# Two graph attention layers on one core: the second layer's first masks made in gaps at the first layer's end, and beta added in the first layer by GpSimd

## The chip, the core and the metric

The kernel runs on one core of one Trainium2 chip, in one launch. The metric is the device time of that launch in microseconds (us). A core has engines that each work through a queue of their own and wait for each other by semaphores: TensorE (PE in the profile; its weight loads are PEld), VectorE (DVE), ScalarE (ACT), GpSimd (POOL), and SyncE (SP), which here only issues DMAs. Tensors lie in on-chip SBUF; TensorE writes to PSUM.

## The reference, cut to what matters

x is 4096 x 128 in f32, adj is 4096 x 4096 in int32 with about two ones a row. Both layers have the form x + layer(relu(x - mean) / std), with a mean and deviation for each row.

```
# layer 0, one head
H = h @ W_fc + b_fc;  s_src = H @ w_att[:128];  s_dst = H @ w_att[128:]
alpha = softmax(where(adj > 0, s_src[:, None] + s_dst[None, :] + b_att, -1e9), axis=1)
x1 = x + alpha @ H
# layer 1, four heads of 32
g = (relu(layernorm(x1)) @ W).reshape(N, 4, 32)
e = leaky_relu(g.a1[:, None] + g.a2[None, :], slope 0.2), masked by adj, softmax for each head
o = (attn @ g).reshape(N, 128)
out = x1 + gamma * layernorm(o) + beta
```

## The kernel before

The 4096 rows are 32 blocks of 128. Work in the first layer goes by s (or t), two blocks at a time, so NT = 16 steps.

**First layer.** SP loads 1 MB quarters of adjacency rows into `stage`. DVE (`compare`, L809) and ACT (L611) turn them into fp8 masks, PE transposes them (`turn`, L1302), and ACT stores them as adjT (`keep`, L603). PE multiplies them with v0, the softmax numerators (`aggregate`, L1344). Three steps later the results of step s come through the epilogue: on DVE `step_sum` (L896) to `step_statistics`, which add the layer's result to the x rows in `xb` (`step_rows`, L927; `step_lone_rows`, L935) to give x1, then `center_rows` (L962) and `center_rstd`. The deviation is on ACT (L671), `flip` (L1280) transposes on PE, ACT copies hT (L678), `project` (L1286) multiplies by the second layer's weights, and ACT writes hx (L688, semaphore h1_made). SP stores the x1 rows to DRAM (L439) and loads the x rows of a later step into the same xb buffer (L445). GpSimd adds up hx into `colsum` (L527).

**The turn.** When all of hx is there, DVE takes maxima of the scores (L1010), PE spreads them (L1399, L1403), DVE makes t_a (L1025) for the column exponentials and four more operations (L1027 to L1037) for the row ones; ACT computes both exponentials (L730, L735). nsj (L1013) are the negated scores, against which row scores are compared. Row scores come out of hx by `flatten_si`, a transposition (L1361), a copy (`copy_si`, L700), DRAM (L467) and a 1 MB broadcast to `srow` (L461), in halves g = 0, 1.

**Second layer.** Four heads by two halves of the rows are eight passes, each over 16 units of 256 columns. The mask of a unit has two parts p. ACT compares srow with nsj for both (L717), or, where the unit is in DVE_UNITS (1, 3, 5, 7, 9 to 13, 15), ACT only the first and DVE the second (`compare_second`, L1052). DVE ands it with adjT (`keep_near`, L1061, semaphore q_made). PE multiplies it with v1 (near, L1421). Then the unit becomes its complement within adjT, by an adding DMA of GpSimd (L546) or by DVE for units 1, 3, 14, 15 (`flip_far`, L1070), and PE multiplies it with the other half of v1 (far). Eight slots hold the units: 0 and 1 lie over the first layer's third stage quarter, 2 and 3 over the fourth, 4 and 5 over its masks. v1 are rows of hx times exponentials, in three bf16 terms; the first quarter of it is made by DVE in two halves (`half_quarter`, L1128 to L1134), others by `v1_product` (L379, L381), ACT (L400, L405) and DVE (L388, L393).

**End.** After the last pass DVE sums the banks (`sums`, L1082), finishes the head (`fin_*`, L1097 to L1122), and takes statistics of the second half's 16 blocks (L1206, `mean_variance`, L328 to L336). ACT makes the deviation (L759) and normalises blocks (L763). The output goes by eight groups of four blocks. Gamma and x1 are applied on GpSimd (L582, L585), by DVE from raw rows (L1247, L1254), or by DVE from ACT's rows (L1260, L1263). Beforehand GpSimd adds beta to all eight groups of reloaded x1 (L576). Each engine's order is its program order; no scheduler moves anything.

## Time and profile before

| | us |
|---|---|
| median of 3 runs (705.6 to 706.58) | 706.22 |
| the profiled execution | 705.43 |
| its span, first to last instruction | 703.6 |
| PE busy | 615.2 (87%) |
| DVE busy | 562.0 (80%) |
| ACT busy | 498.0 (71%) |
| POOL busy | 151.5 (22%) |

The span lies inside the profiled execution's time, with 1.8 us around it. Busy shares are averages over stages with different limits; which engine ends a stage is read from the chain of waits and the timeline. Mean TensorE clock is 0.966 of full speed. A row of the timeline merges instructions of one line that follow each other: its second number is from the first one's start to the last one's end, or their summed time where they lie apart, and x is their count. The square bracket is the time for which the engine was idle before it, and who ended that.

### The profile page before, as it was taken

How to read it: one execution, taken by the hardware profiler on the slowest of the kernel's cores; microseconds unless marked ns; L12 is line 12 of the kernel's file. 1: busy time of each engine (PE TensorE's matmuls, PEld its weight loads, DVE VectorE, ACT ScalarE, POOL GpSimd, SP SyncE). 2: the span in 40 equal slices, each digit the busy share in tenths (PEclk: the TensorE clock that was granted, in tenths of full speed). 3: DMA queues.
4: the chain of work that ended last, by engine and by line, in shares of the span. 5: the costliest groups of instructions: out<-in, count | busy, mean ns of one | idle time of the engine just before them, and what ended most of it. 6: DMA issues, size and time to landing. Idle time of an engine off the chain costs nothing.

```text
span 703.6 us, 22794 instructions
## 1 busy us (share of the span) xinstructions
PE 615.2 (87%) x9998; PEld 531.7 (76%) x9998; DVE 562.0 (80%) x949; ACT 498.0 (71%) x439; POOL 151.5 (22%) x184
## 2 busy tenths in 40 slices
PE   0899999999999964899998999998999998999920
PEld 0775666666666644899998998997998988989920
DVE  5884666565565448988989989989989989999798
ACT  1783655645545419999799897898997997988601
POOL 0000010010000010232222223222322322322285
PEclk9999999999999985999999999999999999999975
DMA  7883799998998221894895786866858947958713
GB/s 234 326 296 136 271 369 363 349 356 347 369 363 310 106 77 62 152 176 120 167 175 130 143 153 158 166 161 122 159 144 152 180 123 144 192 126 167 138 61 119
DMA packets 34784, 138.31 MB, mean 197 GB/s; under 512 B 3841, under 2 KB 12929, under 8 KB 25217
## 3 DMA queue, kind: packets, MB, share of 16 engines
q0 software_dynamic: 13824, 50.34, 37.9%
q1 hardware_dynamic: 20000, 86.19, 32.5%
q8 instruction: 79, 1.29, 0.7%
q10 hardware_dynamic: 864, 0.36, 0.2%
q14 instruction: 17, 0.13, 0.1%
HBM read 82.28 MB, written 4.26 MB: 123 GB/s over the span
## 4 chain that ended last, share of the span: by engine, by line
PE 61%; DVE 30%; ACT 3%; issue 3%; DMA 1%; SPq 0%; DVEq 0%; ACTq 0%
PE ps L1421 31%; PE ps L1344 24%; DVE arena_a L1061 5%; DVE arena_a L1052 4%; DVE arena_b L1082 4%; PE ps L1302 4%; DVE arena_a L1070 3%; PE ps L1286 2%; ACT arena_a L717 2%; DMA arena_b<-in_x_dram 1%; DVE arena_b L1061 1%; DVE arena_b L1097 1%; DVE arena_b L1070 1%; DVE hx L1247 1%; DVE cent_hT L1206 1%
## 5 line engine op out<-in xcount | busy, mean ns | idle before, releaser
L1421 PE MATMUL ps<-arena_b,arena_a 128*128 128x99 bf16 x6144 | 293.5, 208 | 22.4 <-DVE arena_a L1061 12.4
L1421 PEld LDWEIGHTS ps<-arena_b,arena_a 128*128 128x128 fp8e4 x6144 | 280.4, 98 | 29.4 <-DVE arena_a L1061 14.9
L717 ACT ACTIVATE arena_a<-arena_a,nsj 128x2048 int8<-128x2048 f32 x128 | 245.6, 1992 | 20.7 <-PE ps L1421 19.4
L1344 PE MATMUL ps<-arena_b,adjT 128*128 128x388 bf16 x1024 | 174.4, 327 | 1.5 <-DVE arena_b L863 1.5
L1344 PEld LDWEIGHTS ps<-arena_b,adjT 128*128 128x128 fp8e4 x1024 | 99.0, 97 | 67.8 <-issue 1.8
L1061 DVE TENSOR_TENSOR arena_a<-arena_a,adjT 128x1024 uint32<-128x1024 uint32 x96 | 115.9, 1219 | 12.4 <-ACT arena_a L717 5.6
L603 ACT ACTIVATE adjT<-ps 128x1024 uint16<-128x1024 uint16 x64 | 62.3, 1018 | 74.1 <-PE ps L1302 74.0
L546 POOL DMA_DIRECT2D arena_a<-adjT x80 | 76.6, 957 | 155.5 <-PE ps L1421 155.5
L1421 PE MATMUL ps<-arena_b 128*128 128x99 bf16 x2048 | 100.5, 207 | 5.1 <-DVE arena_b L1061 4.6
L1421 PEld LDWEIGHTS ps<-arena_b 128*128 128x128 fp8e4 x2048 | 93.9, 97 | 6.3 <-DVE arena_b L1061 6.3
L717 ACT ACTIVATE arena_b<-arena_a,nsj 128x2048 int8<-128x2048 f32 x48 | 92.5, 1992 | 0.8 <-PE ps L1421 0.8
L809 DVE TENSOR_SCALAR arena_a<-arena_a 128x2048 fp8e4<-128x2048 int32 x48 | 58.6, 1221 | 35.4 <-DMA arena_a<-in_adj_dram 35.0
L1052 DVE TENSOR_SCALAR arena_a<-arena_a,nsj 128x2048 int8<-128x2048 f32 x64 | 82.5, 1289 | 0.0
L527 POOL TENSOR_TENSOR bd<-bd,hx 128x128 f32<-128x128 f32 x32 | 14.8, 461 | 248.9 <-ACT hx L688 244.6
L611 ACT ACTIVATE arena_a<-arena_a,columns 128x2048 fp8e4<-128x2048 int32 x16 | 32.0, 2003 | 19.8 <-DMA arena_a<-in_adj_dram 19.8
L1061 DVE TENSOR_TENSOR arena_b<-arena_b,adjT 128x1024 uint32<-128x1024 uint32 x32 | 39.1, 1221 | 2.0 <-DVE arena_b L1052 0.5
L1302 PEld LDWEIGHTS ps<-ident_h,arena_a 128*128 128x128 f16 x512 | 31.4, 98 | 5.5 <-DVE arena_a L809 1.4
L1302 PE MATMUL ps<-ident_h,arena_a 128*128 128x128 f16 x512 | 34.3, 219 | 1.1 <-ACT adjT L603 1.1
L1082 DVE TENSOR_REDUCE arena_b<-ps 128x132 f32<-128x396 f32 x64 | 31.2, 557 | 2.0 <-PE ps L1421 2.0
L1070 DVE TENSOR_TENSOR arena_b<-arena_b,adjT 128x1024 uint32<-128x1024 uint32 x16 | 19.6, 1225 | 16.5 <-PE ps L1421 16.5
L955 DVE RECIPROCAL rstd<-std 128x2 f32<-128x2 f32 x16 | 2.7, 166 | 33.3 <-ACT std L671 33.3
L546 POOL DMA_DIRECT2D arena_b<-adjT x16 | 15.2, 949 | 61.6 <-PE ps L1421 61.6
(154 smaller groups left out, 456.8 us busy)
## 6 DMA issues: line engine op xcount, KB each, us to landing
arena_a<-in_adj_dram SPq DMA_DIRECT2D x64, 1024.0 KB, 7.3
arena_a<-adjT POOLq DMA_DIRECT2D x80, 512.0 KB, 6.1
arena_a<-si_rows SPq DMA_DIRECT2D x8, 1024.0 KB, 4.6
arena_b<-adjT POOLq DMA_DIRECT2D x16, 512.0 KB, 4.8
arena_b<-in_x_dram SPq DMA_DIRECT2D x4, 512.0 KB, 7.3
arena_b<-in_x_dram SPq DMA_DIRECT2D x16, 128.0 KB, 5.1
x_rows<-arena_b SPq DMA_DIRECT2D x16, 128.0 KB, 2.7
arena_a<-x_rows SPq DMA_DIRECT2D x2, 1024.0 KB, 5.1
```

The costliest lines, as they stand in the source:

```text
L546: pool.dma_start(unit_u16[slot(u)], adj_word[:, n, g * HALF:(g + 1) * HALF], accum_op=ALU.add).then_inc(rest_in[slot(u)], 16)
L603: nc.scalar.activation(to, of, ACT.Copy, scale=KEEP, bias=KEEP_HALVES if q else KEEP_SIGNS).then_inc(adj_kept, 1)
L611: nc.scalar.activation(mask[0], stage[0], ACT.Sign, bias=neg_half[:, :], saturate=False).then_inc(masked_act, 1)
L717: last = nc.scalar.activation(unit_i8[slot(u)][:, :, p], srow[g], ACT.Sign, scale=-1.0, bias=nsj[:, h, jj * 4 + 2 * k + p:jj * 4 + 2 * k + ...
L809: nc.vector.tensor_scalar(mask[q], stage[q], 0.0, -0.5, ALU.is_gt, ALU.add, saturate=False).then_inc(masked, 1)
L1052: nc.vector.tensor_scalar(unit_i8[slot(u)][:, :, 1], srow[g], nsj[:, h, j:j + 1], float(ONE), ALU.is_gt, ALU.mult).then_inc(cmp_dve, 1)
L1061: nc.vector.tensor_tensor(unit_u32[slot(u)], unit_u32[slot(u)], adjacency(g, jj, k), ALU.bitwise_and).then_inc(q_made, 1)
L1070: nc.vector.tensor_tensor(unit_u32[slot(u)], unit_u32[slot(u)], adjacency(g, n // 2, n % 2), ALU.bitwise_xor).then_inc(rest_made, 1)
L1082: nc.vector.tensor_reduce(res[:, 2 * n:2 * n + 2].rearrange("p a b c -> p (a b) c"), ps_acc[:, n, 0:4 * W1].rearrange("p (a s c) -> p a c ...
L1302: last = nc.tensor.transpose(ps_words[hf][:, a * P:(a + 1) * P], mask_words[q][:, a * P:(a + 1) * P], ident_h[:, :])
L1344: last = nc.tensor.matmul(ps_l0[s % 2][B % 2], adj_f8[:, J // 2, B * P:(B + 1) * P, J % 2], v0[:, J, :], start=(J == 0), stop=(J == NB - 1))
L1421: return nc.tensor.matmul(ps_acc[:, n // 2, at:at + W1], unit_f8[slot(u)][:, n * P:(n + 1) * P, p], v1[:, group].rearrange("q s c -> q (s ...
```

## The change

**Turn.** Units 0 to 3 and part of 4 of the first pass are compared and anded while the last steps of the first layer run. For that the row scores of half 0 are flattened and turned at step 14, and nsj of the first 16 blocks is made after step 12. The load of ScalarE's exponential table is put ahead of the last h1 rows by a small Exp. The row exponents, which no mask needs, stand behind the first quarter of v1.

**x1 and beta.** GpSimd adds beta to the x1 rows in xb, stores them and loads the next x rows, all in its own queue; SP keeps the adjacency alone.

**End.** DVE does groups 0, 1 ahead of `sums`, GpSimd only 2 and 3 (before: 0 to 3 and 7), DVE 4 from raw rows (before 4, 5) and 5 to 7 from ACT's rows (before 6). No beta is added there.

```diff
 gpsimd:
+            def keep_rows(s):
+
+                v = s % 2
+                pool.wait_ge(cent_made, NT + s + 1)
+                nc.gpsimd.tensor_tensor(xb[:, v], xb[:, v], bet[:, :].unsqueeze(1).to_broadcast([P, 2, D]), ALU.add)\
+                    .then_inc(x1_beta, 1)
+                pool.wait_ge(x1_beta, s + 1)
+                pool.dma_start(x1_dram[:, s], flat(xb[:, v])).then_inc(x1_stored[v], 16)
+                if s + 2 < NT:
+                    pool.wait_ge(x1_stored[v], 16 * (s // 2 + 1))
+                    pool.dma_start(flat(xb[:, v]), x_v[:, s + 2]).then_inc(xb_in[v], 16)
+
+            pool.wait_ge(beta_in, 16)
+            for s in range(2):
+                pool.dma_start(flat(xb[:, s]), x_v[:, s]).then_inc(xb_in[s], 16)
+            for s in range(NT):
+                keep_rows(s)
+                pool.wait_ge(h1_made, 2 * s + 2)
+                for B in (2 * s, 2 * s + 1):
+                    nc.gpsimd.tensor_tensor(colsum[:, :], colsum[:, :], row(hx, B, slice(0, D)), ALU.add)\
+                        .then_inc(colsum_steps, 1)
+                    pool.wait_ge(colsum_steps, B + 2)
...
-            pool.wait_ge(gb_in, 32)
-            for n in range(NOG):
-                if n % (NOG // 2) == 0:
-                    pool.wait_ge(o_x1[n // (NOG // 2)], 16)
-                nc.gpsimd.tensor_tensor(o_x1_rows(n), o_x1_rows(n),
-                                        bet[:, :].unsqueeze(1).to_broadcast([P, OG, D]), ALU.add)\
-                    .then_inc(o_xbeta, 1)
-            pool.wait_ge(o_xbeta, NOG)
-            for k, n in enumerate((*range(NOG // 2), *POOL_GROUPS)):
-                pool.wait_ge(o_norm, k + 1)
+            pool.wait_ge(gb_in, 16)
+            pool.wait_ge(o_x1[0], 16)
+            pool.wait_ge(bank_read, 2 * HEADS * BANKS + 1)
+            for k, n in enumerate(POOL_GROUPS):
+                pool.wait_ge(o_norm, n + 1)
 scalar:
-            body(NT, NT % 2, False, True, False)
-            copy_si(0)
-            for t in range(NT + 1, NT + 3):
-                body(t, t % 2, False, True, False)
...
+            deviation0(NT - 3)
+            act.wait_ge(q_made, 2)
             act.wait_ge(srow_in[0], 16)
-            compare_unit(0, 0, 0, 0)
+            act.wait_ge(masked, NT * len(DVE_Q))
+            compare_unit(0, 0, 0)
+            turned_rows(NT - 3)
+            deviation0(NT - 2)
+            compare_unit(0, 0, 1)
+            compare_unit(0, 0, 2)
+            projected_rows(NT - 3)
+            turned_rows(NT - 2)
+            projected_rows(NT - 2)
+            compare_unit(0, 0, 3)
+            deviation0(NT - 1)
+            turned_rows(NT - 1)
+            nc.scalar.activation(columns[:, 6:7], eps[:, :], ACT.Exp).then_inc(exp_table, 1)
+            projected_rows(NT - 1)
+            act.wait_ge(transposed, 4 * NT)
+            compare_block(0, 0, 4, 0)
             act.wait_ge(bexp_in, 1)
...
             copy_si(1)
+            compare_block(0, 0, 4, 1).then_inc(cmp_act, 1)
...
-            compare_unit(0, 0, 0, 1)
+            act.wait_ge(nsj_late, 1)
...
+                        if (h, g, jj) == (HEADS - 1, 1, PAIRS - 1):
+                            deviation(0)
 vector:
+            for half in range(2, NT // 2):
+                take(half * 2, 0, True, True, True, half)
+                if half == NT // 2 - 2:
+                    flatten_si(0)
+                    thresholds(slice(0, GB)).then_inc(q_made, 2)
+                take(half * 2 + 1, 1, True, True, True, half)
             take(NT, 0, False, True, True, NT // 2)
+            dve.wait_ge(q_made, 2)
+            dve.wait_ge(srow_in[0], 16)
+            dve.wait_ge(masked, NT * len(DVE_Q))
+            compare_second(0, 0, 0, 1)
+            keep_near(0, 0, 0, 0)
+            keep_near(0, 0, 0, 1)
             take(NT + 1, 1, False, True, True, NT // 2)
             take(NT + 2, 0, False, False, True, NT // 2 + 1)
+            keep_near(0, 0, 1, 0)
+            compare_second(0, 0, 1, 1)
...
             def first_quarter():
+                dve.wait_ge(x1_beta, NT)
...
                     first_quarter()
+                    second_half()
+                    row_exponents()
...
+            scales(0)
             flip_far(H, 1, NU - 2)
             flip_far(H, 1, NU - 1)
+            dve.wait_ge(gb_in, 16)
+            dve.wait_ge(o_x1[0], 16)
+            for k, n in enumerate(FIRST_GROUPS):
+                dve.wait_ge(o_norm, n + 1)
+                scaled_rows(n)
+                finished_rows(n, k + 1)
             sums(H, 1)
             fin_factors(H, 1)
             fin_both(H, 1)
...
-            dve.wait_ge(gb_in, 32)
-            dve.wait_ge(o_xbeta, NOG)
+            dve.wait_ge(o_x1[1], 16)
 tensor:
                 if s >= 0:
                     flip(NT + s, 0, lambda k: cent[:, k, :], NT + s)
-                if t == NT:
-                    project_rows(s)
-                    turn_si(0)
                 if 2 < t <= NT:
                     aggregate(2 * t - 1)
                 if t < NT:
                     turn(2 * t + 1)
-                if s >= 0 and t != NT:
+                if s >= 0:
                     project_rows(s)
                 if t < NT:
```

ScalarE's queue at the turn, before: the deviation, the hT copy and the h1 rows of steps 13, 14 and 15 (L671, L678, L688), then masks (L717).

```order
L671 ACTIVATE std<-mv,columns 128x2
L678 ACTIVATE cent_hT<-ps 128x256
L688 ACTIVATE hx<-ps,rstd 128x136 x2
L700 ACTIVATE arena_d<-ps 64x128
L671 ACTIVATE std<-mv,columns 128x2
L678 ACTIVATE cent_hT<-ps 128x256
L688 ACTIVATE hx<-ps,rstd 128x136 x2
L671 ACTIVATE std<-mv,columns 128x2
L678 ACTIVATE cent_hT<-ps 128x256
L688 ACTIVATE hx<-ps,rstd 128x136 x2
L717 ACTIVATE arena_a<-arena_a,nsj 128x2048 x2
L730 ACT_TABLE_LOAD
```

And now; L719, L723 and L729 are the same three kinds of work, L694 is a comparison for a mask, L747 the table and the small Exp.

```order
L719 ACTIVATE std<-mv,columns 128x2
L694 ACTIVATE arena_a<-arena_a,nsj 128x2048 x2
L723 ACTIVATE cent_hT<-ps 128x256
L719 ACTIVATE std<-mv,columns 128x2
L694 ACTIVATE arena_a<-arena_a,nsj 128x2048 x3
L729 ACTIVATE hx<-ps,rstd 128x136 x2
L723 ACTIVATE cent_hT<-ps 128x256
L729 ACTIVATE hx<-ps,rstd 128x136 x2
L694 ACTIVATE arena_a<-arena_a,nsj 128x2048
L719 ACTIVATE std<-mv,columns 128x2
L723 ACTIVATE cent_hT<-ps 128x256
L747 ACT_TABLE_LOAD
```

Six comparisons now stand between the small operations of the last three steps, and the table load stands ahead of the last h1 rows (L729).

VectorE's queue behind t_a (L1025), before: row exponents, the copy of the column sums (L1040), the first mask (L1061), the first half quarter (L379 to L1134), the second part of unit 1 (L1052) and its mask.

```order
L1027 TENSOR_TENSOR cent_hT<-hx,max 128x128
L1031 SCALAR_TENSOR_TENSOR arena_b<-cent_hT 128x128
L1034 SCALAR_TENSOR_TENSOR cent_hT<-cent_hT,arena_b 128x128
L1037 TENSOR_TENSOR cent_hT<-cent_hT,arena_b 128x128
L1040 COPY hsum<-ps 128x4x32
L1061 TENSOR_TENSOR arena_a<-arena_a,adjT 128x1024
L379 COPY late<-bd 128x16
L381 TENSOR_TENSOR late<-hx,bd 128x16x32
L1128 CAST arena_b<-late 128x8x33
L1130 TENSOR_TENSOR late<-late,arena_b 128x264
L1132 CAST arena_b<-late 128x8x33
L1134 TENSOR_TENSOR arena_b<-late,arena_b 128x8x33
```

And now, behind t_a (L1088 now): the copy, the late thresholds (L1054), then v1.

```order
L1091 COPY hsum<-ps 128x4x32
L1054 TENSOR_SCALAR nsj<-hx 128x4x16
L383 COPY late<-bd 128x16
L385 TENSOR_TENSOR late<-hx,bd 128x16x32
L1174 CAST arena_b<-late 128x8x33
L1176 TENSOR_TENSOR late<-late,arena_b 128x264
L1178 CAST arena_b<-late 128x8x33
L1180 TENSOR_TENSOR arena_b<-late,arena_b 128x8x33
L1174 CAST arena_b<-late 128x8x33
L1176 TENSOR_TENSOR late<-late,arena_b 128x264
L1178 CAST arena_b<-late 128x8x33
L1180 TENSOR_TENSOR arena_b<-late,arena_b 128x8x33
```

Row exponents and masks are gone from ahead of and between the half quarters; the exponents (L1098 to L1108) follow behind them.

GpSimd's queue at the end, before: `rows_for_lone` (L555), eight additions of beta (L576) and five groups.

```order
L555 TENSOR_TENSOR spare<-lone,hsum 128x512
L576 TENSOR_TENSOR arena_a<-arena_a,late 128x512 x8
L582 TENSOR_TENSOR hx<-hx,late 128x4x128
L585 TENSOR_TENSOR arena_a<-hx,arena_a 128x512
L582 TENSOR_TENSOR hx<-hx,late 128x4x128
L585 TENSOR_TENSOR arena_a<-hx,arena_a 128x512
L582 TENSOR_TENSOR hx<-hx,late 128x4x128
L585 TENSOR_TENSOR arena_a<-hx,arena_a 128x512
```

And now, from the last adding DMAs (L539):

```order
L539 DMA arena_a<-adjT 128x2048 x6
L548 TENSOR_TENSOR spare<-lone,hsum 128x512
L570 TENSOR_TENSOR hx<-hx,late 128x4x128
L573 TENSOR_TENSOR arena_a<-hx,arena_a 128x512
L570 TENSOR_TENSOR hx<-hx,late 128x4x128
L573 TENSOR_TENSOR arena_a<-hx,arena_a 128x512
```

Eight additions of beta and three groups are gone from it.

## Rows read from the trace of the kernel before

**Rows 1.** Windows: stretch; busy us of PE, PEld, DVE, ACT, POOL; clock; DMA.
```profile
205.00:218.00 13.00, 13.00 (x103) 8.63 (x102) 7.54 (x21) 6.65 (x10) 0.91 (x2) 1.00 0.89 331
```

**Rows 2.** The chain that ended last, merged: start us, us, what.
```profile
249.02 0.23 PE ps L1280 x2
...
250.61 5.30 PE ps L1344 x32
...
258.09 0.62 DVE arena_b L927 x2
...
292.52 28.74 PE ps L1421 x640
```

**Rows 3.** Timeline, the turn between the layers: start, us, engine, line.
```profile
245.14 0.31 ACT L671 ACTIVATE std<-mv,columns 128x2 f32<-128x2 f32 x1
...
245.61 0.45 POOL L527 TENSOR_TENSOR bd<-bd,hx 128x128 f32<-128x128 f32 x1 [11.93 <-ACT hx L688]
...
264.12 0.38 DVE L1010 TENSOR_REDUCE max<-hx 128x4 f32<-128x128 f32 x1 [3.19 <-ACT hx L688]
...
266.65 0.39 DVE L1025 TENSOR_TENSOR cent_hT<-hx,max 128x128 f32<-128x128 f32 x1
...
268.02 0.29 DVE L1037 TENSOR_TENSOR cent_hT<-cent_hT,arena_b 128x128 f32<-128x128 f32 x1
...
269.09 1.28 ACT L730 ACT_TABLE_LOAD   x1
...
270.93 0.18 DVE L379 COPY late<-bd 128x16 f32<-128x16 f32 x1 [0.53 <-ACT bd L730]
...
273.21 1.28 DVE L1052 TENSOR_SCALAR arena_a<-arena_a,nsj 128x2048 int8<-128x2048 f32 x1
...
276.08 7.89 PE L1421 MATMUL ps<-arena_b,arena_a 128*128 128x99 bf16 x128 [8.62 <-DVE arena_b L1128]
...
286.22 5.78 ACT L717 ACTIVATE arena_b<-arena_a,nsj 128x2048 int8<-128x2048 f32 x3
...
291.24 1.22 DVE L1061 TENSOR_TENSOR arena_b<-arena_b,adjT 128x1024 uint32<-128x1024 uint32 x1
```

**Rows 4.** Transfers by line: queue, count, KB, median us to landing.
```profile
arena_b<-in_x_dram SPq DMA_DIRECT2D x16, 128.0 KB, 5.1
x_rows<-arena_b SPq DMA_DIRECT2D x16, 128.0 KB, 2.7
```

**Rows 5.** Page, costliest groups: shapes, count, busy us, mean ns, idle.
```profile
L546 POOL DMA_DIRECT2D arena_a<-adjT x80 | 76.6, 957 | 155.5 <-PE ps L1421 155.5
```

**Rows 6.** Timeline, end of the kernel, columns as in rows 3.
```profile
669.89 3.91 DVE L1082 TENSOR_REDUCE arena_b<-ps 128x132 f32<-128x396 f32 x8 [2.05 <-PE ps L1421]
...
671.57 12.18 POOL L576 TENSOR_TENSOR arena_a<-arena_a,late 128x512 f32<-128x512 f32 x8
...
675.20 1.65 DVE L1102 TENSOR_TENSOR arena_b<-arena_b 128x528 f32<-128x528 f32 x1
...
681.44 3.19 DVE L1206 BATCH_NORM_STATS2 cent_hT<-hx 128x6 f32<-128x128 f32 x16
...
687.76 0.18 DVE L336 SCALAR_TENSOR_TENSOR mv<-cent_hT,mv 128x16 f32<-128x16 f32 x1
...
689.01 5.37 DVE L1247 SCALAR_TENSOR_TENSOR hx<-hx,mv,late 128x128 f32<-128x128 f32 x4
...
689.13 3.19 ACT L763 ACTIVATE hx<-hx,fac,rstd 128x128 f32<-128x128 f32 x8 [0.85 <-DVE fac L1216]
...
698.61 1.14 DVE L1254 SCALAR_TENSOR_TENSOR arena_a<-hx,rstd,arena_a 128x128 f32<-128x128 f32 x4
...
700.38 0.69 DVE L1263 TENSOR_TENSOR arena_a<-hx,arena_a 128x512 f32<-128x512 f32 x1
```

**Rows 7.** Timeline, DVE lines of mean_variance while GpSimd computes nothing.
```profile
652.83 0.19 DVE L328 TENSOR_TENSOR cent_hT<-cent_hT 128x16 f32<-128x16 f32 x1
...
653.62 0.18 DVE L336 SCALAR_TENSOR_TENSOR mv<-cent_hT,mv 128x16 f32<-128x16 f32 x1
```

More of the change, by code:

```diff
@@ L689, in body, with deviation, compare_block, compare_unit @@
                                              scale=rstd[:, 2 * v + k:2 * v + k + 1]).then_inc(h1_made, 1)
+            def deviation(g):
+                blk = slice(g * GB, (g + 1) * GB)
+                act.wait_ge(o_aggr, 7 * (g + 1))
+                nc.scalar.activation(std[:, blk], mv[:, blk, 1], ACT.Sqrt, bias=eps[:, :]).then_inc(o_std, 1)
+            def compare_block(h, g, n, p):
+                u = (2 * h + g) * NU + n
+                return nc.scalar.activation(unit_i8[slot(u)][:, :, p], srow[g], ACT.Sign, scale=-1.0,
+                                            bias=nsj[:, h, 2 * n + p:2 * n + p + 1])
+            def compare_unit(h, g, n):
+                u = (2 * h + g) * NU + n
+                if user_before(u) is not None:
+                    act.wait_ge(rest_used, user_before(u) + 3)
+                if u == 6:
+                    for k in range(2):
+                        act.wait_ge(x1_stored[k], 16 * (NT // 2))
+                for p in range(1 if n in DVE_UNITS else 2):
+                    last = compare_block(h, g, n, p)
+                last.then_inc(cmp_act, 1)
             body(2, 0, True, False)
@@ L753, in _, with normalise @@
                             v1_high(act, *V1_HIGHS[at])
[L756 to L759 removed]
+            def normalise(g, groups):
                 act.wait_ge(o_bias_made, g + 1)
[L761 removed]
+                for n in groups:
                     for B in range(n * OG, (n + 1) * OG):
@@ L765, in _ @@
                     last.then_inc(o_norm, 1)
+            normalise(0, FIRST_GROUPS + POOL_GROUPS)
+            deviation(1)
+            normalise(1, SHARED_GROUPS)
         @block.vector
@@ L991, in _ @@
             take(3, 1, True, True, True, 1)
-            for half in range(2, NT // 2):
-                take(half * 2, 0, True, True, True, half)
-                take(half * 2 + 1, 1, True, True, True, half)
             def flatten_si(g):
```

224 lines of the change are left out of this document (106 added, 118 removed).

## The prediction

> **What bounds the kernel now.** I read the times first. The profiled execution took 705.43 us, 1.8 more than its span; it stands 0.8 under the median of the runs, 706.22. I make the sum on the profiled execution and lay the difference on the median.
>
> Busy time by stretches shows the first layer bound by PE: 13.00 of 13.0 us, DVE 7.54, ACT 6.65 [rows 1]. What is added there to DVE, ACT or GpSimd is free as long as nothing comes late for PE. The chain of waits has PE again for most of the second layer: each of the eight passes holds one unbroken run of 28.74 us, the first at 292.52 [rows 2]. The change leaves units, transfers and order inside the passes alone, so a pass that starts early should shift all behind it. Between lie two stretches in which PE is not the bound: from 255.9 (end of the last aggregate, 250.61 + 5.30 [rows 2]) to 292.5, and from 669.9 to the end [rows 6]. They are 36.6 and 33.7 us, and the change rewrites both.
>
> **The turn.** In the timeline the reader is to see a single file [rows 3]: hx complete at 264.1, t_a made at 266.65 + 0.39 = 267.0, table load at 269.09, the exponentials up to 270.9, DVE's first v1 operation at 270.93, PE starting at 276.08, the mask of unit 6 begun at 291.24. No idle time stands at the table load: ACT was in a comparison when t_a came. Three things are to be costed.
>
> (a) When hx is complete. PE now has its last aggregate ahead of project(13). The transposition before it ended at 249.25 and it began at 250.61 [rows 2], with the hT copy and the projection between. Without them the last `step_sum` comes about 1.1 us earlier (1.36 less PE's own switch of operation). On ACT, comparisons now stand between the small operations; one costs 5.78/3 = 1.93 us [rows 3]. From the end of the first deviation at 245.45 [rows 3] I lay them out, the small ones at 0.3 to 0.65: unit 0 to 249.3, hT(13), deviation, units 1 and 2 (three comparisons) to 255.9, h1(13) to 256.5, hT(14), h1(14) at about 258.3, unit 3 to 260.3, deviation and hT(15) to 261.0. With the table load of 1.28 [rows 3] it is 262.3, and h1(15) ends about 263.1, against 264.1. On DVE, masks at 1.22 and second parts at 1.28 [rows 3] fill the wait for h1(15) and end at about 263.3. GpSimd's work beside them may delay that. I take 0.6 us gained, from 0 to 1.0.
>
> (b) The table is there already, and ACT's half unit ends at 265.1. t_a comes at 266.4; the exponentials wait for the column sums on PE and run 266.9 to 267.4. DVE copies the sums, makes the late thresholds, and starts the product at 267.5, not 270.93: 3.4 us gained, the 0.6 of (a) within it.
>
> (c) From 270.93 to 291.24 [rows 3] DVE's queue held no wait worth naming, 20.3 us. Out of it go the masks of units 1 and 2 and the second parts of 1 and 3: 2 x 1.22 + 2 x 1.28 = 5.0. Into it come the row exponents, that ran from t_a's end at 267.0 to 268.3: 1.3 [rows 3]. 20.3 - 5.0 + 1.3 = 16.6, so unit 6 begins at 267.5 + 16.6 = 284.1 instead of 291.24: 7.1 us earlier. ACT ended unit 6's comparison at 286.22 + 3.86 = 290.1; its queue is shorter by the comparisons made early, but it now waits for DVE's remainder of v1. I get 283.3, 0.8 us before DVE wants it. PE starts at about 269.9; v1's second quarter still releases it at unit 4, as before.
>
> Turn: **7.1 us gained**, from 4 to 8. The low end is (a) giving nothing (0.6), ACT late by 1.5 and DVE slowed by GpSimd by 1.
>
> **A page against the row.** From the table load's start to DVE's product, which waits for the exponentials, it is 1.84 us [rows 3], 0.5 of it the exponentials themselves; so I count the load at its 1.28 and nothing idle behind it. The Trainium skill, "ScalarE: Activation LUTs", section What ACT_TABLE_LOAD costs, adds a drain of about 1.38 us to each switch of tables. By that rule the last h1 rows would come at 264.5 and the turn would gain 5.7 us. No such wait stands in this trace, so the row decides.
>
> **x1 and beta in the first layer.** GpSimd gets 16 additions of 256 columns and 30 DMA issues (two more loads at the start). `step_rows` on DVE waits for the x rows. For them GpSimd now does: column sums of an earlier step (1.5), the addition (0.65, between 0.45 for 128 columns [rows 3] and 1.5 for 512, 12.18/8 [rows 6]), the store and its landing (2.7), the load (5.1) [rows 4], and two issues at 0.96 [rows 5]: 11.9 us. In the steady state the timeline leaves 17 us for it, and the cost is nothing. The last one is tight: h1(12) is there at 245.6, when the column sums begin [rows 3], and `step_rows` of step 15, at 258.09 before [rows 2], would now come at 257.0: 11.4 us. At the medians it costs 0.5. But the adjacency is all loaded by then, the transfers should land sooner, and I put nothing. At the start GpSimd loads 256 KB beside the first adjacency: between 0 and 0.6 us (256 KB at the rate of 331 GB/s [rows 1] is 0.8, partly beside work); I take 0.2 lost. Port conflicts have DVE's 5.5 idle us in 13 [rows 1] as cover.
>
> **The end.** DVE waited 2.05 us before `sums` [rows 6]. Groups 0 and 1 cost 4 x 0.69 [rows 6] and gaps, 2.8, in that place, so `sums` start 0.8 later and end at 674.6. GpSimd now has four operations, not eight additions of beta (12.18 us [rows 6]) and ten more; at 1.3 each they run from 672.4 to about 677.8. What GpSimd's work does to DVE the rows show: mean_variance took 687.94 - 684.63 = 3.3 us at the end [rows 6] and 653.80 - 652.83 = 0.97 in a pass [rows 7]. From the end of `sums` to the statistics it was 681.44 - 673.80 = 7.6 us. Now the first two operations meet GpSimd and cost what they did, to 676.85: 3.1 [rows 6]. The four behind cost two tensor operations at 0.69 and two small ones at 0.19 [rows 6, 7], with gaps 1.9. That is 5.0, to 679.6. The statistics take 3.2 as before, to 682.8; mean_variance 1.0, to 683.8; deviation, reciprocal and bias 0.9, to 684.7, against 689.01 [rows 6].
>
> ACT then normalises twelve blocks at 3.19/8 = 0.40 [rows 6], to 689.5. DVE does group 4 in 2 x 1.14 and a gap, 2.35 (alone, as at 698.61; 5.37 for one half of it with GpSimd beside it [rows 6]), and three groups of 2 x 0.69 and gaps, 1.44 each: 684.7 + 2.35 + 4.3 = 691.4. Before, the last operation ended at 700.38 + 0.69 = 701.07 [rows 6]. **9.7 us gained.** Bounds: 8 if GpSimd's four operations stretch to meet three more of DVE's, 10.5 if they meet none. If DVE's wait before `sums` were not there, groups 0 and 1 would cost 2.8 and not 0.8.
>
> **Sum.** -7.1 + 0.2 - 9.7 = -16.6 us: 688.8 on 705.43, 689.6 on the median. I give 689.8.
>
> **Rivals.** (1) The early start is not passed on: ACT, which runs without a pause through the first pass, or one late input holds it, and 2 to 4 of the 7.1 us remain. For it speaks that no idle time stands before ACT's rows from 269 on; against it, that its queue is shorter by six and a half comparisons. 693 to 695; chance 0.17. (2) The end gives 3 us less, because `sums` wait behind groups 0 and 1 for ACT's rows or the reloaded x1, or because GpSimd stays beside DVE for longer: 693; 0.12. Both, 696: 0.04. (3) Slower: GpSimd's transfers bound the first layer. If each issue is held behind DVE's 1.2 us comparisons, the ring from h1 over the x rows to the next h1 passes its 17 us; it decides from 5 us more on. For a loss it must stretch each 13 us step by 16.6/13 steps = 1.3 us, so about 4 us more in three steps, 9 in all. The adding DMAs are issued in 0.96 us beside a busy DVE [rows 5], so I doubt it. 707 to 712; chance 0.03. A smaller form that costs 2 to 6 us, 692 to 696: 0.06. The Trainium skill, "SBUF — State Buffer", section "Who interferes with whom", bears on this one: descriptors of a DMA from GpSimd's queue are not written while DVE is in a two-port operation, which speaks against moving them there. (4) More gained, 684 to 687, if hx comes a full 1 us earlier and GpSimd meets nothing: 0.08. The forecast, 687 to 692: 0.50.
>
> **Range and chances.** 686.5 to 695.5 leaves out about 0.06 below and 0.1 above. Within 0.2% (1.4 us), about what a measurement of this kernel can tell from no change, only the near end of (3) would fall: same 0.01, slower 0.03, faster 0.96.
>
> **What would show it.** PE's first second-layer product at about 270; unit 6's mask at about 284; the table load ahead of the last h1 rows with nothing idle behind it; no wait of DVE for the x rows; mean_variance at 1 us at the end; 20.7 us from the start of `sums` (670.7) to the last DVE operation (691.4), where it was 31.2; all of it shifted by the turn. Wrong would be: PE idle in the first layer, a first pass that gives part of the turn back, group 4 in more than 2.5 us.

## The result

The changed kernel takes 689.78 us (median of 4 runs, 689.71 to 689.83), the kernel before 706.23 in the same comparison: a ratio of 0.9768, 95% interval 0.9751 to 0.9785. It is faster by 16.45 us. Its profiled execution took 689.83 us, 1.8 more than its span, and 15.6 less than that of before.

The page has the same picture as before, with GpSimd busier by 18 us:

```profile
span 688.0 us, 22436 instructions
PE 614.9 (89%) x9998; PEld 532.0 (77%) x9998; DVE 557.8 (81%) x950; ACT 499.3 (73%) x444; POOL 169.4 (25%) x218
```

**The turn**, in the timeline (start, us, engine, line, operation), answers to [rows 3]:

```profile
261.99 1.28 ACT L747 ACT_TABLE_LOAD   x1
263.40 0.64 ACT L729 ACTIVATE hx<-ps,rstd 128x136 f32<-128x136 f32 x2
264.13 0.38 DVE L1075 TENSOR_REDUCE max<-hx 128x4 f32<-128x128 f32 x1
266.59 0.39 DVE L1088 TENSOR_TENSOR cent_hT<-hx,max 128x128 f32<-128x128 f32 x1
267.50 0.52 ACT L758 ACTIVATE bd<-cent_hT 128x128 f32<-128x128 f32 x2 [1.56 <-PE ps L1477]
268.15 0.18 DVE L383 COPY late<-bd 128x16 f32<-128x16 f32 x1 [0.22 <-ACT bd L758]
270.62 7.62 PE L1489 MATMUL ps<-arena_b,arena_a 128*128 128x99 bf16 x128 [3.22 <-DVE arena_b L1180]
273.36 0.51 ACT L764 ACTIVATE arena_d<-cent_hT 128x128 f32<-128x128 f32 x2 [3.30 <-DVE cent_hT L1108]
284.87 1.22 DVE L931 TENSOR_TENSOR arena_b<-arena_b,adjT 128x1024 uint32<-128x1024 uint32 x1
290.26 1.23 DVE L931 TENSOR_TENSOR arena_a<-arena_a,adjT 128x1024 uint32<-128x1024 uint32 x1 [1.02 <-ACT arena_a L694]
```

The table load now stands ahead of the last rows of h, DVE's first product for v1 follows the exponentials at once, and unit 6's mask (284.87) is 6.37 us earlier. ACT, which had no pause here before, waits 3.30 us for the row exponents. PE's granted clock is at the lower of its two levels (0.50, 1.2 GHz) in all windows from 261 to 273 us, and was from 261 to 279 in the kernel before; in both it fell while PE stood idle, and in neither does PE end this stretch, since it waits for VectorE's masks. The chain of waits has the first unbroken run of PE at 286.15, where it was 292.52 [rows 2]:

```profile
286.15 28.74 PE ps L1489 x640
```

**The end**, in the same view, answers to [rows 6]:

```profile
657.75 1.22 DVE L1116 TENSOR_TENSOR arena_b<-arena_b,adjT 128x1024 uint32<-128x1024 uint32 x1 [0.86 <-PE ps L1489]
664.42 3.90 DVE L1128 TENSOR_REDUCE arena_b<-ps 128x132 f32<-128x396 f32 x8
666.10 1.25 POOL L570 TENSOR_TENSOR hx<-hx,late 128x512 f32<-128x512 f32 x1
669.84 1.65 DVE L1148 TENSOR_TENSOR arena_b<-arena_b 128x528 f32<-128x528 f32 x1
671.01 1.61 POOL L573 TENSOR_TENSOR arena_a<-hx,arena_a 128x512 f32<-128x512 f32 x1
673.53 0.69 DVE L1168 TENSOR_TENSOR hx<-arena_b,wj 128x512 f32<-128x512 f32 x1
674.25 3.19 DVE L1258 BATCH_NORM_STATS2 cent_hT<-hx 128x6 f32<-128x128 f32 x16
677.47 0.19 DVE L332 TENSOR_TENSOR cent_hT<-cent_hT 128x16 f32<-128x16 f32 x1
678.26 0.18 DVE L340 SCALAR_TENSOR_TENSOR mv<-cent_hT,mv 128x16 f32<-128x16 f32 x1
679.31 4.72 ACT L791 ACTIVATE hx<-hx,fac,rstd 128x128 f32<-128x128 f32 x12 [0.53 <-DVE fac L1268]
680.36 1.14 DVE L1322 SCALAR_TENSOR_TENSOR arena_a<-hx,rstd,arena_a 128x128 f32<-128x128 f32 x4
684.79 0.69 DVE L1288 TENSOR_TENSOR arena_a<-hx,arena_a 128x512 f32<-128x512 f32 x1
```

GpSimd is done at 672.6. While it works, DVE's L1148 takes 1.65 us, afterwards its operations have their own length, mean_variance 0.97 us (677.47 to 678.44). The last operation ends at 685.48, 21.06 us behind the start of the sums; it was 31.2 [rows 6].

**The first layer.** No row of DVE's epilogue waits for the x rows. GpSimd waits for its own stores (view of waits: engine, line, for whom, total, times, longest), and its loads land 6.0 us after issue, against 5.1 on SyncE's queue before [rows 4]:

```profile
POOL arena_b L523 <- DMA x_rows<-arena_b: 38.6, 14, 6.5
arena_b<-in_x_dram POOLq DMA_DIRECT2D x16, 128.0 KB, 6.0
```

**Where the 15.6 us went.** Five marks cut the span into stretches. Each number below is a time of the profile of that kernel: PE's first product; hx complete (DVE's reduction to max begins); PE's first run of 28.74 us; the start of the last sums; the end of the last DVE operation.

| kernel | first product | hx | run | sums | end | first product to hx | hx to run | run to end |
|---|---|---|---|---|---|---|---|---|
| before | 18.55 | 264.12 | 292.52 | 669.89 | 701.07 | 245.57 | 28.40 | 408.55 |
| after | 18.74 | 264.13 | 286.15 | 664.42 | 685.48 | 245.39 | 22.02 | 399.33 |
| late_masks | 19.09 | 264.74 | 297.18 | 675.51 | 696.58 | 245.65 | 32.44 | 399.40 |
| late_rows | 18.76 | 263.87 | 291.19 | 669.50 | 690.56 | 245.11 | 27.32 | 399.37 |
| no_preload | 19.04 | 264.38 | 287.67 | 665.99 | 687.06 | 245.34 | 23.29 | 399.39 |
| beta_end | 18.87 | 263.18 | 285.21 | 663.16 | 688.58 | 244.31 | 22.03 | 403.37 |
| old_groups | 18.90 | 264.36 | 286.37 | 664.19 | 688.76 | 245.46 | 22.01 | 402.39 |
| quiet_start | 18.69 | 263.40 | 285.42 | 663.76 | 684.82 | 244.71 | 22.02 | 399.40 |
| act_fill | 19.02 | 263.70 | 285.71 | 664.03 | 685.09 | 244.68 | 22.01 | 399.38 |
| pool_one | 18.79 | 264.25 | 286.26 | 664.58 | 685.30 | 245.46 | 22.01 | 399.04 |
| slow_rows | 18.96 | 264.32 | 286.35 | 664.67 | 685.73 | 245.36 | 22.03 | 399.38 |
| group_in_wait | 18.88 | 264.32 | 286.33 | 664.12 | 685.21 | 245.44 | 22.01 | 398.88 |
| best2 | 19.23 | 264.01 | 286.03 | 663.81 | 683.86 | 244.78 | 22.02 | 397.83 |

From before to after: start +0.19, first product to hx -0.18, hx to run -6.38, run to end -9.22, together -15.59. The first two of these are not yet the change's own, since PE's start varies between executions (experiment 6). Kernels that share the code of a stretch agree in it to 0.1 us, except from the first product to hx, of which below.

### The profile page after: what moved, and what is told of

Read it like the earlier page. It is cut to its first block, busy times and chain, and to the rows that moved or that the text cites. A ratio compares the mean times of both kernels' runs of the same rounds, so it can differ in the third digit from the quotient of the medians.

```text
span 688.0 us, 22436 instructions
## 1 busy us (share of the span) xinstructions
PE 614.9 (89%) x9998; PEld 532.0 (77%) x9998; DVE 557.8 (81%) x950; ACT 499.3 (73%) x444; POOL 169.4 (25%) x218
## 3 DMA queue, kind: packets, MB, share of 16 engines
q8 instruction: 79, 1.29, 0.8%
## 4 chain that ended last, share of the span: by engine, by line
PE 61%; DVE 28%; ACT 5%; issue 3%; DMA 2%; SPq 0%; DVEq 0%; ACTq 0%
PE ps L1489 31%; PE ps L1411 23%; DVE arena_a L931 6%; DVE arena_b L1128 4%; DVE arena_a L922 4%; PE ps L1369 4%; ACT arena_a L694 3%; DVE arena_a L1116 2%; PE ps L1353 2%; DMA arena_b<-in_x_dram 2%; DVE arena_b L1116 1%; DVE arena_b L1143 1%; DVE arena_b L931 1%; DVE cent_hT L1258 1%; PE ps L1347 1%
## 5 line engine op out<-in xcount | busy, mean ns | idle before, releaser
L694 ACT ACTIVATE arena_a<-arena_a,nsj 128x2048 int8<-128x2048 f32 x128 | 245.6, 1991 | 19.2 <-PE ps L1489 19.2
L539 POOL DMA_DIRECT2D arena_a<-adjT x80 | 77.3, 966 | 149.4 <-PE ps L1489 149.4
L694 ACT ACTIVATE arena_b<-arena_a,nsj 128x2048 int8<-128x2048 f32 x48 | 92.5, 1991 | 0.8 <-PE ps L1489 0.8
L1116 DVE TENSOR_TENSOR arena_b<-arena_b,adjT 128x1024 uint32<-128x1024 uint32 x16 | 19.6, 1225 | 16.6 <-PE ps L1489 16.6
L1128 DVE TENSOR_REDUCE arena_b<-ps 128x132 f32<-128x396 f32 x64 | 31.2, 558 | 0.0
L539 POOL DMA_DIRECT2D arena_b<-adjT x16 | 15.4, 960 | 61.6 <-PE ps L1489 61.6
```

Source lines behind the costliest of these rows:

```text
L539: pool.dma_start(unit_u16[slot(u)], adj_word[:, n, g * HALF:(g + 1) * HALF], accum_op=ALU.add).then_inc(rest_in[slot(u)], 16)
L694: return nc.scalar.activation(unit_i8[slot(u)][:, :, p], srow[g], ACT.Sign, scale=-1.0, bias=nsj[:, h, 2 * n + p:2 * n + p + 1])
L1116: nc.vector.tensor_tensor(unit_u32[slot(u)], unit_u32[slot(u)], adjacency(g, n // 2, n % 2), ALU.bitwise_xor).then_inc(rest_made, 1)
L1128: nc.vector.tensor_reduce(res[:, 2 * n:2 * n + 2].rearrange("p a b c -> p (a b) c"), ps_acc[:, n, 0:4 * W1].rearrange("p (a s c) -> p a c ...
```

## The experiments

Ratios are to the kernel before, measured beside it; each has a 95% interval of about 0.0015 to either side. The changed kernel's 689.78 is the time they are compared with. Some experiments move less than that interval; there the stretches of the table decide. Line numbers move by a few from kernel to kernel; operation and tiles tell which row is meant.

**1. late_masks**: the masks of units 0 to 4 are made only when h is complete; the comparisons leave ScalarE's last steps of the first layer, the masks VectorE's, and both go into the first pair.

```diff
-        EARLY = 4
+        EARLY = 1
...
-            compare_unit(0, 0, 0)
...
-            keep_near(0, 0, 0, 0)
...
                 if at == 0:
+                    keep_near(0, 0, 0, 0)
                     first_quarter()
+                    compare_second(0, 0, 0, 1)
+                    keep_near(0, 0, 0, 1)
                     second_half()
                     row_exponents()
```

> The changed kernel, with the masks of units 0 to 4 made after hx is complete, as before; the table preload, PE's new order and the row exponents behind the first quarter stay. Theory: DVE's queue from the first product to unit 6's mask holds the masks of units 1 and 2 and two second parts more (5.0 us), unit 0's mask stands ahead of the product (1.2 us), and ACT's whole comparison pair for unit 0 puts the exponentials about 0.7 us later: unit 6 begins 6 to 7 us later than in the changed kernel, of which hx, free of comparisons between, gives back up to 0.7. Time 695.5 to 697. Rival 1 (the early masks matter little, the preload and PE's order carry the turn): 691 to 692.5.

Measured 700.83 us (ratio 0.9917, 0.9901 to 0.9934): 11 us lost, outside both expectations. The trace names what I had left out:

```profile
277.50 0.51 ACT L760 ACTIVATE arena_d<-cent_hT 128x128 f32<-128x128 f32 x2 [6.56 <-DVE cent_hT L1098]
281.83 1.23 DVE L927 TENSOR_TENSOR arena_a<-arena_a,adjT 128x1024 uint32<-128x1024 uint32 x1 [2.34 <-ACT arena_a L694]
283.20 5.33 PE L1480 MATMUL ps<-arena_b,arena_a 128*128 128x99 bf16 x64 [3.87 <-DVE arena_a L927]
```

In the changed kernel the row exponents stand behind v1's first quarters on DVE. ACT waits for them, and its comparisons stand behind that wait. With the masks made early the wait is 3.30 us and harmless; with the masks late it is 6.56 us, and DVE and then PE wait for the comparisons behind it. The change's two moves lean on each other, and this kernel had undone only one.

**2. late_rows**: to part the two, late_masks with the row exponents ahead of the first mask, as in the kernel before.

```diff
                 if at == 0:
+                    row_exponents()
                     keep_near(0, 0, 0, 0)
...
                     second_half()
-                    row_exponents()
```

> As late_masks (no mask of the second layer before h is complete), but VectorE makes the row exponents ahead of the first mask, where the kernel before had them. The early table load, beta in the first layer and the new end stay. This takes back the one term of the prediction that the early masks were to give, VectorE's queue from its first product to unit 6's mask (20.3 us before, 16.7 now). Theory: late_masks lost 11 us because ScalarE stood 6.6 us waiting for row exponents that came late on VectorE; with these first, the masks cost only the 3.7 us of the term and 0.3 to 0.6 us for a later h: 693.5 to 694.5. Rival: masks made late cost as much whatever the order of the exponents, 698 to 701.

Measured 695.0 us (694.93 to 695.53; ratio 0.9835). ACT's wait is gone:

```profile
269.96 0.50 ACT L760 ACTIVATE arena_d<-cent_hT 128x128 f32<-128x128 f32 x2
270.12 0.17 DVE L383 COPY late<-bd 128x16 f32<-128x16 f32 x1
289.91 1.22 DVE L927 TENSOR_TENSOR arena_b<-arena_b,adjT 128x1024 uint32<-128x1024 uint32 x1
```

So late masks alone cost 5.3 us from hx to the run (27.32 against 22.02), the order of the row exponents in late_masks the other 5.1. The theory holds against its rival, but its size was short: 3.7 us, where 5.3 are lost, and the time lies 0.5 above the range. I had counted only the queue from DVE's first product to unit 6 (289.91 - 270.12 = 19.8 us, against 16.7), and not that the product itself comes 6.25 us behind hx instead of 4.02, as the row exponents and a mask stand ahead of it again.

**3. no_preload**: without the small exponential that loads ACT's table early.

```diff
-            nc.scalar.activation(columns[:, 6:7], eps[:, :], ACT.Exp).then_inc(exp_table, 1)
```

> The changed kernel without the small Exp, so that the exponential table is loaded at the first real one, behind its waits. Theory: 1.28 us between the column sums and the exponentials, hx no earlier, since the load lay beside PE's projection of step 15 (262.0 to 263.3 against 262.1 to 263.4): 691.1, 1.3 us slower. If each switch of tables also cost a drain of 1.38 us on ACT: 2.7 us slower, 692.4. Rival (the load finds a gap in ACT's queue while it waits for the column sums, 265.9 to 267.5): no change, 689.8.

Measured 691.17 us (ratio 0.9782): 1.4 us lost, as expected for a load of 1.28 with nothing behind it. The load waits for PE's column sums, and the exponentials start 1.29 us after it:

```profile
267.73 1.28 ACT L757 ACT_TABLE_LOAD   x1 [1.54 <-PE ps L1476]
269.02 0.51 ACT L757 ACTIVATE bd<-cent_hT 128x128 f32<-128x128 f32 x2
```

The stretch from hx to the run grew by 1.27. With late_rows this closes the turn: the 6.38 us are 1.1 to 1.3 of the table and 5.3 of masks made early with the row exponents behind the first product.

**4. beta_end**: GpSimd loads and stores the x rows in the first layer but adds beta at the end, with the new assignment of groups.

```diff
-                nc.gpsimd.tensor_tensor(xb[:, v], xb[:, v], bet[:, :].unsqueeze(1).to_broadcast([P, 2, D]), ALU.add)
...
             pool.wait_ge(bank_read, 2 * HEADS * BANKS + 1)
+            for n in range(NOG):
+                nc.gpsimd.tensor_tensor(o_x1_rows(n), o_x1_rows(n),
+                                        bet[:, :].unsqueeze(1).to_broadcast([P, OG, D]), ALU.add)
```

> The changed kernel with beta added at the end again: GpSimd adds it to the eight groups ahead of its groups 2 and 3, as before; the other assignments, groups 0 and 1 ahead of the sums among them, stay. Theory (GpSimd beside DVE makes the end long): mean_variance is 3.3 us again, L1314 over 1 us a block, and the stretch from the sums to the last DVE operation grows from 21.1 to about 29: 697 to 698.5. Rival (the new assignment of groups carries the end, not the absence of beta): 691 to 693.

Measured 693.21 us (692.94 to 694.01; ratio 0.9816): 3.4 us lost, and neither range held it: it is 3.8 below the theory's and 0.2 above the rival's. The mechanism is there, at half the size: the eight additions take 12.18 us beside DVE.

```profile
664.85 12.18 POOL L570 TENSOR_TENSOR arena_a<-arena_a,late 128x512 f32<-128x512 f32 x8
671.49 1.52 DVE L1168 TENSOR_TENSOR arena_b<-arena_b,spare 128x512 f32<-128x512 f32 x1
678.63 1.13 DVE L336 TENSOR_SCALAR mv<-cent_hT 128x16 f32<-128x16 f32 x1
682.29 1.13 DVE L1320 SCALAR_TENSOR_TENSOR hx<-hx,mv,late 128x128 f32<-128x128 f32 x4
```

L1168 (L1162 in the changed kernel) takes 1.52 us instead of 0.63, and mean_variance runs from 677.93 to 681.21. But GpSimd's groups end at 682.3, just where DVE's own group begins, so DVE's part behind the variance keeps its length; I had let them meet. From run to end it is 4.04 us more, and 4.35 from the last pass's flip on (32.08 us against 27.73): a short idle of DVE that costs the changed kernel 0.3 to 0.4 us in its last pass stands elsewhere here (see Passes below). Against that, hx comes earlier: 244.31 us after the first product, where quiet_start and act_fill have 244.7. The 16 additions in the first layer thus cost about 0.4 us there, by one profile. The rows show where: in the changed kernel DVE's L987 at 258.02 takes 1.30 us and its mask at 261.29 1.72 us, each beside one of GpSimd's additions; in beta_end the same two take 0.61 and 1.21.

**5. old_groups**: beta stays in the first layer, the groups are those of before.

```diff
-        FIRST_GROUPS, POOL_GROUPS, VECTOR_GROUPS, SHARED_GROUPS = (0, 1), (2, 3), (4,), (5, 6, 7)
+        FIRST_GROUPS, POOL_GROUPS, VECTOR_GROUPS, SHARED_GROUPS = (), (0, 1, 2, 3), (4, 5), (7, 6)
```

> The changed kernel with the groups assigned as before (GpSimd 0 to 3 and 7, DVE 4, 5 from raw rows and 6 from ACT's), beta still added in the first layer. Theory: GpSimd now has ten operations from 666 on, 13 us, the head's end and mean_variance meet them all, and the end grows by 3 to 4 us: 693 to 694. Rival (only the eight additions of beta were too many): 690 to 691.

Measured 693.26 us (ratio 0.9814): 3.5 us lost, in the expected range. GpSimd's eight operations meet two more of DVE's ahead of the statistics (one is L1167, L1162 in the changed kernel), and its last group meets DVE's own:

```profile
672.65 1.52 DVE L1167 TENSOR_TENSOR arena_b<-arena_b,spare 128x512 f32<-128x512 f32 x1
681.98 2.15 DVE L1327 SCALAR_TENSOR_TENSOR arena_a<-hx,rstd,arena_a 128x128 f32<-128x128 f32 x4
684.06 2.20 DVE L1319 SCALAR_TENSOR_TENSOR hx<-hx,mv,late 128x128 f32<-128x128 f32 x4
```

From the last pass's flip to the end it is 3.0 us more (30.74 against 27.73). With beta_end's 4.35 that is 7.4 of the end's 9.6; the remaining 2.2 stand only in the kernel before, where both are as they were and GpSimd works beside DVE's own groups too (5.37 us for L1247 [rows 6]).

**6. quiet_start**: is the start's loss due to beta's load? It and GpSimd's first x loads begin only after the first v0 chunks.

```diff
-            act.dma_start(bet, beta.partition_broadcast(P)).then_inc(beta_in, 16)
...
-            pool.wait_ge(beta_in, 16)
+            pool.wait_ge(v0_made, 2)
+            pool.dma_start(bet, beta.partition_broadcast(P)).then_inc(beta_in, 16)
```

> Beta's load is issued by GpSimd instead of ScalarE, and it and the first two loads of rows of x start only after the first values v0 are made, so nothing new is on the queues while x is read at the start. Theory: the load of beta lengthened x's own loads (the last one landed 0.19 us later) and that delayed the first layer; then 0.2 to 0.7 us come back and the time is 689.1 to 689.6. Rival: the 0.7 us lost before step 13 are scatter in where TensorE's rate rises, and the time stays 689.8.

Measured 689.52 us (689.26 to 690.70; ratio 0.9765). The profile alone would have spoken for the theory: hx 0.73 us earlier. But act_fill, whose loads at the start are those of the changed kernel, shows the same. PE's early products come out of two rates. In the changed kernel, then in act_fill:

```profile
24.41 1.02 PE L1353 MATMUL ps<-arena_d,cent_hT 128*128 128x130 f32 x4
25.49 0.61 PE L1353 MATMUL ps<-arena_d,cent_hT 128*128 128x130 f32 x4
```

```profile
23.40 0.95 PE L1354 MATMUL ps<-arena_d,cent_hT 128*128 128x130 f32 x4
24.41 0.61 PE L1354 MATMUL ps<-arena_d,cent_hT 128*128 128x130 f32 x4
```

The step comes 5.0 to 5.3 us behind the first product in quiet_start, act_fill, slow_rows, late_rows, beta_end and best2, 6.4 to 6.6 us in after, late_masks, no_preload, pool_one and old_groups, and over 7 us in group_in_wait. It carries 0.6 to 0.7 us on: PE's last aggregate starts 230.2 to 230.5 us behind the first product in the quick ones and 231.0 to 231.1 in the others, group_in_wait among them. Kernels whose code at the start is the same stand on both sides, so the rival holds: the step is scatter, not the change. (act_fill's five executions fall into two lots, 689.22, 689.44, 689.55 and 690.62, 690.73, but they are 1.2 us apart and the upper lot has no profile, so that these are the two starts isn't shown.) What makes the step stays open. The granted clock reads 1.00, the upper of its two levels, from 20 to 30 us in both. Yet the rows before the step are as long as at the lower level: two transpositions take 0.63 us there and 0.38 behind it, and at the turn 0.69 where the clock reads 0.50 and 0.38 where it reads 1.00. What can belong to the change is at most the 0.19 us by which the first product came later, and quiet_start doesn't settle even that.

**7. act_fill**: unit 5's comparison ahead of ACT's wait for the row exponents.

```diff
+            compare_unit(0, 0, 5)
             act.wait_ge(si_out[0], 16)
             act.wait_ge(aexp_in, 2)
```

> ScalarE makes unit 5's mask ahead of its wait for the row exponents instead of behind it. Theory: it fills a wait of 3.3 us and takes 1.2 us or so out of ScalarE's queue later, but VectorE's own queue sets when unit 6's mask is made, of which only a wait of 1.0 us on ScalarE stands in the way: 0 to 0.4 us faster than the changed kernel, 689.4 to 689.8. Rival: ScalarE's queue sets the start of the second layer's products as much as VectorE's, and over 1 us comes back, 688.8 or less.

Measured 689.55 us (ratio 0.9766), no difference, and hx to run is 22.01 as before. ACT's 3.30 us are idle that costs nothing; DVE's queue sets the turn.

**8. slow_rows**: what beta in the first layer may cost. GpSimd gets eight more additions per step between a store and the next load.

```diff
                 if s + 2 < NT:
+                    for k in range(PAD):
+                        nc.gpsimd.tensor_tensor(pad[:, :], pad[:, :], pad[:, :], ALU.add).then_inc(padded, 1)
+                        pool.wait_ge(padded, s * PAD + k + 2)
                     pool.wait_ge(x1_stored[v], 16 * (s // 2 + 1))
```

> GpSimd has eight additions more in each step of the first layer, 5 to 6 us, between the store of x's rows with beta and the next load of rows of x, so each load of rows starts later. Theory: in the steady steps the rows land about 6.4 us before VectorE wants them and stay hidden; only the last steps, where VectorE goes faster, come late, by 1.5 to 4 us: 691.5 to 694. Rival A: all of it is hidden, 689.8. Rival B: the ring of store, load and addition closes at this length and each of the 16 steps pays, over 700.

Measured 690.83 us (690.08 to 691.32; ratio 0.9780): 1.05 us lost. The profile has the last additions and the last load, and two rows of DVE:

```profile
248.15 5.70 POOL L526 TENSOR_TENSOR bd<-bd 128x128 f32<-128x128 f32 x8
254.14 0.56 POOL L529 DMA_DIRECT2D arena_b<-in_x_dram  x1 [0.30 <-POOL bd L526]
248.17 1.01 DVE L987 SCALAR_TENSOR_TENSOR arena_b<-late,small,arena_b 128x128 f32<-128x128 f32 x2
249.22 0.92 DVE L995 SCALAR_TENSOR_TENSOR arena_b<-spare,small,arena_b 128x128 f32<-128x128 f32 x2
```

The load starts 3.6 us later than the 250.53 of the changed kernel, not 5 to 6: part of the additions lies in the 2 us for which GpSimd waited for its store anyhow, and in the steady steps they take 4.62. From the first product to hx it is 245.36, 0.66 more than in the others of the quick start. The steady steps hide all of it (PE's last aggregate is no later than in those others) and only the end pays. But it doesn't pay for late x rows, as the theory has it: the last load lands 2.2 us after its issue, `step_rows` of step 15 begins at 257.14, 0.04 us behind the row ahead of it, and no row of the epilogue waits for the x rows. What became longer is what DVE does beside the added work: 1.01 and 0.92 us in the rows above, where the changed kernel has 0.62 and 0.61, and 2.76 us instead of 2.37 for the next two masks. So the 0.66 us seen in the profile are the price of GpSimd's additions beside DVE, and the x rows still came in time with their last load 3.6 us later. The other 0.4 us of the median stand in no row.

**9. pool_one, group_in_wait, best2**: is there more at the end? pool_one leaves GpSimd one group and gives DVE groups 3 to 7 from ACT's rows. group_in_wait puts DVE's first group between the last two flips:

```diff
             flip_far(H, 1, NU - 2)
-            flip_far(H, 1, NU - 1)
...
                 finished_rows(n, k + 1)
+                if k == 0:
+                    flip_far(H, 1, NU - 1)
```

best2 joins group_in_wait with one group on GpSimd, group 3 on DVE while it would wait for the deviation, and group 4 by DVE alone.

> At the end GpSimd makes one group of outputs instead of two; VectorE makes groups 3 to 7 from the rows that ScalarE normalises. Theory: VectorE's operations in the end are long only while GpSimd works beside them (1.65, 1.13 and 1.46 us against 0.7 or less); GpSimd stops 3 to 4 us earlier, VectorE takes one group more, and the sum is about 1.1 us less: 688.7. Rival: the variance alone sets the end, VectorE only waits more and one group more costs 0.5 us: 690.0 to 690.3.

> The first group of outputs on VectorE stands between the last two flips instead of behind them, in a wait of 1.64 us for TensorE. Theory: the last sums begin 1.3 us earlier and are then bound by TensorE's last products, which ended 2.0 us before the sums did, so 1.2 us come off: 688.6. Rival: TensorE's last bank is what the sums wait for already, or GpSimd's additions begin earlier and meet more of VectorE's factors: 689.8.

> group_in_wait, and in the end GpSimd makes one group only, VectorE groups 3 (while it would wait for the deviation) and 4 by itself, and 5 to 7 from ScalarE's rows. The run with one group on GpSimd had its variance 1.7 us earlier but waited for ScalarE's rows, 1.54 us a group; with group 4 by hand ScalarE has three groups only. Expected 1.2 us for the first part and 0.7 us for the second: 687.9. Rival: ScalarE's last rows still come last, and only the 1.2 us are seen: 688.6.

pool_one: 689.78 us (ratio 0.9764). The variance is 1.9 us earlier against the sums, but now ACT, at 1.54 us a group, comes last at each of DVE's groups, and 0.3 us remain from run to end. Its first wait:

```profile
679.26 0.69 DVE L1282 TENSOR_TENSOR hx<-hx,late 128x512 f32<-128x512 f32 x1 [0.39 <-ACT hx L791]
```

group_in_wait: 689.23 us (688.51 to 689.55; ratio 0.9749), 0.5 us and not 1.2. The sums still wait for PE's bank, 0.72 us, and I had counted only with the end of the last product.

best2: 688.23 us (687.85 to 689.05; ratio 0.9739, 0.9726 to 0.9752), 1.5 us below the changed kernel in both median and stretch, of 1.9 expected. DVE's chain in its end:

```profile
663.81 3.91 DVE L1128 TENSOR_REDUCE arena_b<-ps 128x132 f32<-128x396 f32 x8 [0.72 <-PE ps L1493]
669.25 0.71 DVE L1148 TENSOR_TENSOR arena_b<-arena_b 128x528 f32<-128x528 f32 x1
675.87 0.68 DVE L1282 TENSOR_TENSOR hx<-hx,late 128x512 f32<-128x512 f32 x1
683.17 0.69 DVE L1288 TENSOR_TENSOR arena_a<-hx,arena_a 128x512 f32<-128x512 f32 x1
```

L1148 is short again, and behind the start of the sums DVE has no wait left. It is GpSimd's second group that makes L1148 and L1152 long: they take 1.65 and 1.13 us in the changed kernel, 0.71 and 0.19 in pool_one and here. The intervals of best2 and the changed kernel just touch (0.9752 and 0.9751), so the gain rests on the table's 1.50 us from run to end more than on the ratios.

## Why the prediction was right, and where its terms were not

The time was forecast at 689.8 and came at 689.78. The turn and the end came within 0.1 us of their terms; that the time fits to 0.02 is luck, as the last point has it.

- **(a) hx 0.6 us earlier.** Against the first product it came only 0.18 us earlier, but that holds the scatter of PE's start. A mark behind the scatter is PE's last aggregate but one, before and after:

```profile
243.57 5.45 PE L1344 MATMUL ps<-arena_b,adjT 128*128 128x388 bf16 x32
```

```profile
244.31 5.45 PE L1411 MATMUL ps<-arena_b,adjT 128*128 128x388 bf16 x32
```

  From it to hx it is 20.55 us before and 19.82 after: 0.73 gained. The last aggregate starts 1.37 us earlier against this mark (forecast about 1.1), and 0.64 go to the comparisons, the masks and GpSimd's additions put in behind it.
- **(b) and (c), 7.1 us with (a).** hx to run gave 6.38, the prediction 6.5; from the mark of (a) to the run it is 48.95 us before and 41.84 after, 7.11 gained of 7.1. DVE's queue from the first product to unit 6 was forecast at 16.6 and took 284.87 - 268.15 = 16.7. The table load had nothing idle behind it. Behind the load of no_preload, too, the next row began 1.29 us after its start. The Trainium skill, "ScalarE: Activation LUTs", section What ACT_TABLE_LOAD costs, adds a drain of 1.38 us; by an estimate from that page no_preload would have lost 2.7 us. It lost 1.4, and the measurement decides.
- **Not seen in (c):** that the row exponents behind v1 are safe only because the masks are early. The step named ACT's queue, but as a bound from the comparisons' lengths. Late_masks shows it at 5.1 us.
- **Start +0.2.** +0.19 at the first product. A further 0.55 us up to the mark of (a) is the scatter of PE's start: before's profile has that mark 225.02 us behind its first product, act_fill 224.87 and the changed kernel 225.57.
- **Passes 0.** From run to the last pass's flip it is 371.60 us against 371.22. The rows show one place for it, an idle of DVE behind its own comparison in the last pass:

```profile
632.22 1.23 DVE L931 TENSOR_TENSOR arena_b<-arena_b,adjT 128x1024 uint32<-128x1024 uint32 x1 [0.47 <-DVE arena_b L922]
```

  It stands once in every profile's passes. In the changed kernel and all but one of its variants it comes 346.1 us behind the first run, and run to flip is 371.60 to 371.67; in beta_end it comes at 532.79, in the kernel before at 441.54, and run to flip is 371.29 and 371.22. So in the last pass it costs 0.3 to 0.4 us and elsewhere it is hidden. What makes it was not tried.
- **x rows 0.** The x rows never held DVE, not even with 4.6 to 5.7 us of extra work in each step; their last load landed 3.3 us after its issue, sooner than the 5.1 of the sum, as I had assumed. The cost lies where I had put none: the additions run beside DVE and cost 0.4 us (beta_end); eight more a step cost 0.66 in the profile of slow_rows. GpSimd's last issues took 0.54 us, one of them 1.57, beside a busy DVE. The Trainium skill, "SBUF — State Buffer", section "Who interferes with whom", has descriptors of such a DMA wait while DVE is in a two-port operation; if they did, it stayed within these issues.
- **End -9.7.** From flip to last operation 27.73 us against 37.33: -9.6. The sums start 0.5 us later against the flip (forecast 0.8). From the sums on it is 21.06, forecast 20.7: up to the statistics 0.9 more, because GpSimd met three of DVE's operations and not two, the third being L1152 (1.13 against 0.19); from the statistics on 0.6 less. Variance 0.97 us as said.
- **The sum** on the profiled execution was -16.6 and measured -15.6; on the medians it was -16.45, as before's profiled run lay 0.8 below its median, by which the forecast had been raised. So the steps missed by 1.0: 0.55 at the start, 0.38 in the last pass, 0.1 at the end. The median fits because the changed kernel's profiled run lay at its median and not 0.8 below it, and because 0.2 had been added in rounding 689.6 to 689.8. Neither has to do with the steps that missed.

Rival 1, that the early start is not passed on, is refuted: the sums of the passes keep the 6.37 up to the last one. Rival 3 didn't happen either: the last loads began 3.6 us later in slow_rows and DVE still didn't wait for them.

## What to carry to other kernels

- Work taken from a busy stretch and made earlier in gaps is worth its length on the queue that bounds, here 5.3 us of DVE. Undo such a move alone and its neighbours may pay more: a later producer (the row exponents) had taken the slack.
- Before a loss of under 1 us is put down to an edit, look for it in a kernel whose code in that stretch is the same. Here 0.7 us came and went by itself.
- At an end where one engine slows another, it counts which operations meet, not how many run: eight additions cost 4.35 us, because they met the factors and the variance, and nothing at DVE's last groups.
